# The order of a slot in a cross-attention and feed-forward kernel: the next Q ahead of the value products, the maxima taken out behind them

## The chip, the cores and the metric

The kernel runs on one core of a Trainium2 chip. The metric is the device time of one execution in microseconds (us), taken as the median of several runs. Five engines work beside each other, each in the order of its own program: TensorE (PE), VectorE (DVE), ScalarE (ACT), GpSimd (POOL), and SyncE (SP), which issues the transfers. They meet only at semaphores: an engine that waits at one holds up everything behind it in its own program.

## The reference

```python
x = x + xattn(layernorm(x), ctx, ctx, mask, Wq, bq, Wk, bk, Wv, bv, Wo, bo)   # 16 heads of 32
x = x + ffn(layernorm(x), w_gate, w_up, w_down)

q = heads(query @ Wq + bq) / sqrt(32); k = heads(key @ Wk + bk); v = heads(value @ Wv + bv)
scores = where(mask == 0, -1e20, einsum('bhqd,bhkd->bhqk', q, k))
out = einsum('bhqk,bhkd->bhqd', softmax(scores), v) @ Wo + bo

# ffn: activations rounded to 8 bits per row, weights rounded to -1, 0, 1 by their mean absolute value
gate = silu(bitlinear(x, w_gate)); up = bitlinear(x, w_up); ffn = bitlinear(gate * up, w_down)
```

x has 8 batches of 512 rows of 512, the context 120 rows per batch, the inner width of the feed-forward is 2048.

## The kernel before

The attention comes first, in 32 slots: slot s is batch s // 4 and a group of four heads s % 4. The feed-forward follows in 32 tiles of 128 rows. Projections of the attention run in three products of split numbers (high and low halves, called `_hi` and `_lo`), so nearly every result that PE leaves in a bank is read twice: ACT rounds the high half out, then DVE subtracts it for the low half.

The order of the work is written by hand, once for each engine, in a function `slot(s)` of each of the five programs (SP line 423, POOL 615, PE 787, ACT 1008, DVE 1265). On PE a slot is made of these steps:

- `head_scores(s)` (line 702): scores of four heads, in four banks SC, each head on 32 rows of the array. The first product of a head waits until the exponentials of slot s - 1 have read that head's bank (`probs_out`).
- `turn_x(s + 5)` (658): a tile of normalized x, transposed into the bank PJ. ACT (`turned_x`, 920) and DVE (`split_x`, 1121) take it out as `xn_hi` and `xn_lo`. The tile was normalized by DVE's `norm1` (1105) and POOL's `rstd1_of` and `norm1_apply` (525, 533).
- from slot 5 on `project_o(s - 5)` (754): the output projection of a tile of an earlier batch, in the bank OX. It waits for `v_out`, DVE's reading of OX for the slot before. Its last third reads `att_lo`.
- `turn_max(s)` (720): the column maxima that DVE found (`maxima`, 1148) are transposed; DVE reduces them (`split_max`, 1159) and POOL spreads them (`spread_max`, 559).
- `value_product(s - 1)` (737): the value products of the slot before into PV, and their denominators into DEN. DVE then makes the attention (`attention_out`, 1172), ACT rounds it (`high_att`, 946), POOL takes the low half (`low_att`, 551).
- `project_q(s + 1)` (681): twelve products of 512 columns into PJ (OX before slot 5). ACT and DVE take it out (`projected_q`, `split_q`).
- `take_max(s)` (729): subtracts the maxima from the scores, four products. Only then can ACT's `exponentials(s)` (955) run.
- `project_kv(s + 2)` (667): K and V. ACT (`projected_k`, 928) and DVE (`split_k`, `value_bias`, 1134 and 1141) take them out of OX.

From slot 5 on the first third of `project_q` stands ahead of `take_max` and the other two thirds behind it. DVE goes through a slot as maxima, split_x, split_max, first_sum (the residual sum, 1188), attention_out, norm1, split_q, split_k, value_bias. In slots 0 to 5 ACT also sums the absolute values of the feed-forward's weights (`sum_abs`, 915), 24 chunks, four a slot, from four buffers `w_abs` that SP fills again as they come free; in slot 7 PE adds these sums up in PJ and waits for DVE to have read them. In slots 28 to 31 DVE and POOL begin with the feed-forward's normalization (`norm2`, `step_of`, `norm2_root`, `norm2_apply`).

Of the kernel before, what the change touches and what calls it, by code (L numbers as in the profile page):

```python
# [124 lines left out]
def build(nc, x, ctx_t, mask_row, wq, wk, wv, wo, bq, bk, bv, bo, w_all, out):  # L125
    with ExitStack() as stack:
# [396 lines left out]
        def _(pool):  # L523
# [84 lines left out]
            nc.gpsimd.tensor_scalar(bq_sb[:], bq_sb[:], DH ** -0.5, 0.0, ALU.mult, ALU.add).then_inc(setup_pool, 1)  # L608
            rstd1_of(2)
            rstd1_of(3)  # L610
            for n in (4, 5, 6):
                rstd1_of(n)
                norm1_apply(n)

            def slot(s):
                spread_max(s)
                if 1 <= s < 5:
                    low_wo(s - 1)
                if 4 <= s < 31:
# [12 lines left out]
                if s + 7 < NS:  # L632
                    rstd1_of(s + 7)
                    norm1_apply(s + 7)

# [21 lines left out]
        def _(pe):  # L657
# [62 lines left out]
            def turn_max(s):  # L720
                pe.wait_ge(part_out, (s + 1) * (HG + 1))
                if s >= 2:
                    pe.wait_ge(den_step, (s - 2) * 4 + 1)
                elif s == 0:
                    pe.wait_ge(q_lo_out, 1)
                nc.tensor.transpose(DEN[:, 0:P], part[:].rearrange("p h r j -> p (h r j)"), ident[:])\
                    .then_inc(max_turned, 1)

# [58 lines left out]
            def slot(s):  # L787
                head_scores(s)
                if s == 7:
                    pe.wait_ge(w_abs_out, CHUNKS)  # L790
                    nc.tensor.matmul(PJ[:, 0:CHUNKS], ones[:], w_sums[:], start=True, stop=True).then_inc(w_sum, 1)
                    pe.wait_ge(w_step, 1)
                if s < 5:
                    pe.wait_ge(v_out, s + 1)
                    project_q(s + 1, OX)
                if s + 5 < NS:
                    if s == 0:
                        pe.wait_ge(xn_lo_out, 5)
                    elif s <= 5:
                        pe.wait_ge(v_out, s + 2)  # L800
                    turn_x(s + 5, PJ)
                if s >= 5:
                    pe.wait_ge(v_out, min(s + 2, NS))
                    if s == 31:
                        pe.wait_ge(x1_out, 27)
                    project_o(s - 5 if s < 31 else 27, OX)
                turn_max(s)
                if s > 0:
                    value_product(s - 1)
                if s < 5:  # L810
                    take_max(s)
                if s + 5 < NS:
                    pe.wait_ge(xn_lo_out, s + 6)
                if 5 <= s < NS - 1:
                    project_q(s + 1, PJ, 0, 1)
                if s >= 5:
                    take_max(s)
                if 5 <= s < NS - 1:
                    project_q(s + 1, PJ, 1, 3)
                if s + 2 < NS:  # L820
                    if s >= 5:
                        pe.wait_ge(x1_out, s - 4)
                    project_kv(s + 2, OX if s >= 5 else PJ)
                if s == 30:
                    pe.wait_ge(x1_out, 26)
                    project_o(26, OX)

            for s in range(NS):
                slot(s)

            def gate_up(t, u, four, pair=None):
# [82 lines left out]
        def _(act):  # L914
# [86 lines left out]
            projected_q(0, DEN)  # L1001
            projected_k(0, OX)
            projected_k(1, PV)
            turned_x(4, PJ)
            high_wq(2)
            high_wq(3)

            def slot(s):
                if s >= 5 and s + 5 < NS:
                    turned_x(s + 5, PJ)  # L1010
                if 4 * s < CHUNKS:
                    sum_abs(4 * s)
                    sum_abs(4 * s + 1)
                if s < 5:
                    projected_q(s + 1, OX)
                    turned_x(s + 5, PJ)
                if 4 * s < CHUNKS:
                    sum_abs(4 * s + 2)
                if 0 <= s - 8 < CHUNKS:
                    ternary(s - 8)  # L1020
                exponentials(s)
                if 5 <= s < NS - 1:
                    projected_q(s + 1, PJ)
                if s > 0:
                    high_att(s - 1)
                if 1 <= s < 5:
                    high_wo(s - 1)
                if s + 2 < NS:
                    projected_k(s + 2, OX if s >= 5 else PJ)
# [74 lines left out]
        def _(dve):  # L1104
# [154 lines left out]
            norm1(5)  # L1259
            split_k(1, PV)  # L1260
            value_bias(1, PV)
            split_x(4, PJ)
            norm1(6)

            def slot(s):
                if s == 31:
                    first_sum(26, OX)
                maxima(s)
                if s == 7:

                    dve.wait_ge(w_sum, 1)
                    nc.vector.tensor_reduce(w_mean[:], PJ[:, 0:CHUNKS].rearrange("p (w n) -> p w n", w=3),
                                            AX_X, ALU.add).then_inc(w_step, 1)
                    dve.wait_ge(w_step, 1)
                    nc.vector.tensor_scalar(w_mean[:], w_mean[:], 1.0 / (F * D), Q_EPS, ALU.mult, ALU.max)\
                        .then_inc(w_step, 1)
                    dve.wait_ge(w_step, 2)
                    nc.vector.reciprocal(w_scale[:], w_mean[:]).then_inc(w_step, 1)
# [6 lines left out]
                if s == 0:  # L1285
                    low_wq(2)
                    low_wq(3)
# [19 lines left out]
            for s in range(NS):  # L1307
                slot(s)

            def hidden(t, u, two, where=None):  # L1310
# [115 lines left out]
```

## Time and profile before

| | |
|---|---|
| median of three runs | 749.01 us (747.11 to 750.24) |
| the profiled execution's own time | 747.75 us |
| its span from first to last instruction | 746.0 us, mean granted clock 0.997 |
| busy PE, DVE, ACT, POOL | 724.4 us (97%), 571.2 (77%), 488.9 (66%), 300.5 (40%) |
| the attention's slots, then the feed-forward | up to about 392 us, then the rest |

The span is what the trace covers; the time of an execution is 1.75 us longer. Where PE is busy nearly all the time, the end is set by what PE does, how long it takes over it, and the few places where it waits. Busy time of the others matters only where one of them makes PE wait.

### The profile page before, as it was taken

To read this page: it belongs to the slowest core of one execution; us is meant where nothing else is said; L and a number is where in the kernel's file an instruction comes from. 1 tells how busy PE (TensorE), PEld (TensorE's weight loads), DVE (VectorE), ACT (ScalarE), POOL (GpSimd) and SP (SyncE) were. 2 spreads that over 40 slices of the span, in tenths; PEclk is the share of its full clock that TensorE was granted. 3 is DMA by queue.
4 is the path that set the end of the run, shared out by engine and by line. 5 is a ranking of instruction groups with operands and counts; after the bars stand their busy time and mean duration, and the time that the engine had idled before them with its cause. 6 is when DMAs were issued, how large, how long until landed. Compare 5 with 4: busy or idle time off the path is not lost.

```text
span 746.0 us, 13496 instructions
## 1 busy us (share of the span) xinstructions
PE 724.4 (97%) x4182; PEld 416.1 (56%) x4182; DVE 571.2 (77%) x1235; ACT 488.9 (66%) x680; POOL 300.5 (40%) x340
## 2 busy tenths in 40 slices
PE   8898989999999999999999999999999999999997
PEld 7565666767676676766655444444444444444443
DVE  6687767787777778766776688888888888888874
ACT  3688435556555555655554678888788777887873
POOL 4555736555454655532665122333223332233300
PEclk9999999999999999999999999999999999999999
DMA  9967342534444353437277356555565555555552
GB/s 313 367 217 283 112 133 95 170 119 149 134 134 155 115 170 103 137 113 270 100 242 251 99 114 155 150 139 127 128 154 147 138 126 130 152 145 142 128 99 81
DMA packets 126790, 116.32 MB, mean 156 GB/s; under 512 B 87967, under 2 KB 88991, under 8 KB 126743
## 3 DMA queue, kind: packets, MB, share of 16 engines
q1 hardware_dynamic: 126455, 115.72, 52.5%
q8 instruction: 26, 0.43, 0.2%
q14 instruction: 21, 0.17, 0.1%
q10 hardware_dynamic: 288, 0.00, 0.0%
HBM read 72.18 MB, written 23.07 MB: 128 GB/s over the span
## 4 chain that ended last, share of the span: by engine, by line
PE 81%; POOL 5%; ACT 4%; issue 4%; DVE 4%; DMA 3%; SPq 0%; POOLq 0%; DVEq 0%; ACTq 0%
PE bank L859 13%; PE bank L764 12%; PE bank L843 12%; PE bank L845 12%; PE bank L697 11%; PE bank L744 4%; PE bank L712 3%; PE bank L748 3%; PE bank L674 3%; PE bank L677 3%; DMA w_abs<-in_w_all 3%; PE bank L664 2%; PE bank L733 2%; ACT hid L1049 1%; ACT gate L1042 1%
## 5 line engine op out<-in xcount | busy, mean ns | idle before, releaser
L843 PE MATMUL bank<-w_tern,xq_b 128*128 128x512 bf16 x512 | 194.0, 379 | 3.3 <-DVE hid L1316 2.2
L845 PE MATMUL bank<-w_tern,xq_b 128*128 128x512 bf16 x512 | 194.0, 379 | 0.0
L960 ACT ACTIVATE probs<-bank 128x512 f32<-128x512 f32 x128 | 66.1, 603 | 108.5 <-PE bank L733 108.4
L859 PE MATMUL bank<-w_tern,hid_t 128*128 128x512 bf16 x512 | 129.8, 379 | 0.0
L1042 ACT ACTIVATE gate<-bank,s_gu 128x512 f32<-128x512 f32 x128 | 86.5, 677 | 54.1 <-PE bank L845 53.7
L1316 DVE TENSOR_TENSOR hid<-bank,gate 128x512 f32<-128x512 f32 x128 | 88.1, 688 | 37.6 <-ACT gate L1042 35.1
L572 POOL TENSOR_TENSOR ve<-mv,consts 128x1 f32<-128x1 f32 x32 | 6.1, 191 | 214.8 <-DVE mv L1202 214.8
L1319 DVE TENSOR_REDUCE hmax<-hid 128x1 f32<-128x512 f32 x128 | 87.8, 686 | 4.4
L843 PEld LDWEIGHTS bank<-w_tern,xq_b 128*128 128x128 bf16 x512 | 50.0, 98 | 69.8 <-issue 12.3
L1049 ACT ACTIVATE hid<-hid,consts,hq 128x1024 f32<-128x1024 f32 x62 | 76.6, 1235 | 13.7 <-DVE hq L1333 13.7
L1153 DVE TRANSPOSE_TENSOR_REDUCE part<-bank 128x16 f32<-128x512 f32 x128 | 80.2, 684 | 6.5 <-PE bank L716 6.5
L859 PEld LDWEIGHTS bank<-w_tern,hid_t 128*128 128x128 bf16 x512 | 50.1, 98 | 60.2
L845 PEld LDWEIGHTS bank<-w_tern,xq_b 128*128 128x128 bf16 x512 | 50.1, 98 | 57.0
L556 POOL TENSOR_TENSOR att_lo<-rden,att_hi 128x512 fp32r<-128x512 f32 x32 | 41.3, 1291 | 83.2 <-ACT att_hi L953 83.2
L1057 ACT ACTIVATE hid_q<-hid,consts 128x1024 bf16<-128x1024 f32 x62 | 71.2, 1148 | 2.5
L580 POOL TENSOR_SCALAR z<-xl,mv,rstd 128x512 f32<-128x512 f32 x32 | 66.6, 2082 | 0.1
L536 POOL TENSOR_SCALAR x_in<-x_in,mv,rstd 128x512 f32<-128x512 f32 x28 | 58.3, 2082 | 2.9
L566 POOL TENSOR_TENSOR spread<-mm,near 128x512 fp32r<-128x512 f32 x32 | 33.5, 1048 | 64.4 <-DVE mm L1169 64.4
L925 ACT ACTIVATE xn_hi<-bank 128x512 fp32r<-128x512 f32 x32 | 19.2, 600 | 38.5 <-PE bank L664 38.5
L1130 DVE SCALAR_TENSOR_TENSOR q_lo<-bank,bq_sb,q_hi 128x512 fp32r<-128x512 f32 x32 | 24.0, 749 | 25.9 <-ACT q_hi L939 25.8
L544 POOL TENSOR_TENSOR x_res<-x_res,bo_sb 128x512 f32<-128x512 f32 x32 | 40.9, 1284 | 0.0
L697 PE MATMUL bank<-xn_hi,wq_hi 128*128 128x512 f32 x128 | 38.9, 426 | 0.3 <-ACT xn_hi L925 0.3
(112 smaller groups left out, 1282.3 us busy)
## 6 DMA issues: line engine op xcount, KB each, us to landing
w_abs<-in_w_all SPq DMA_DIRECT2D x24, 512.0 KB, 5.9
w_raw<-in_w_all SPq DMA_DIRECT2D x24, 512.0 KB, 5.2
x_in<-in_x SPq DMA_DIRECT2D x32, 256.0 KB, 3.2
x_res<-in_x SPq DMA_DIRECT2D x32, 256.0 KB, 3.2
x_d<-x SPq DMA_DIRECT2D x32, 256.0 KB, 2.1
xl<-x_d SPq DMA_DIRECT2D x32, 256.0 KB, 2.7
x_b<-x_d SPq DMA_DIRECT2D x32, 256.0 KB, 3.1
out_y<-y_out SPq DMA_DIRECT2D x32, 256.0 KB, 2.0
```

Of the source, the lines that this page charges most:

```text
L580: nc.gpsimd.tensor_scalar(z[:, two, :], xl[:, four, :], mv2[:, four, 0:1], rstd2[:, four:four + 1], ALU.subtract, ALU.mult).then_inc(z_out, 1)
L697: mm_ = nc.tensor.matmul(where[:], w_part[:, m, c, :], x_part[b % 2][:, c, :], start=(k == 0 and c == 0), stop=(k == 2 and c == KC - 1))
L764: mm_ = nc.tensor.matmul(where[:], a_part[:, b % 2, m, j * P:(j + 1) * P], w_part[:, m, :], start=(k == 0), stop=(k == len(O_PARTS) - 1))
L843: nc.tensor.matmul(gates[:], xq_b[:, four, c, :], w_tern[:, unit_place(u), c, :], start=(c == 0), stop=(c == KC - 1))
L845: mm_ = nc.tensor.matmul(ups[:], xq_b[:, four, c, :], w_tern[:, unit_place(FU + u), c, :], start=(c == 0), stop=(c == KC - 1))
L859: mm_ = nc.tensor.matmul(YB[two][:], hid_t[:, four, quarter * KC + c, :], w_tern[:, unit_place(2 * FU + quarter), c, :], start=(quarter == ...
L1042: nc.scalar.activation(gate[:, u % 2, :], (where or GB[u % 2])[:], ACT.Silu, scale=s_gu[:, four, 0:1])\
L1049: nc.scalar.activation(hid[:, two, cols], hid[:, two, cols], ACT.Identity, scale=hq[:, two:two + 1], bias=consts[:, 5:6]).then_inc(hid_rou ...
L1057: nc.scalar.activation(hid_q[:, two, cols], hid[:, two, cols], ACT.Identity, bias=consts[:, 2:3]).then_inc(hid_cast, 1)
L1153: nc.vector.tensor_reduce(part[:, hl, 0, :], SC[hl][:].rearrange("p (j r) -> p j r", r=32), AX_X, ALU.max, apply_transpose=True).then_inc( ...
L1316: nc.vector.tensor_tensor(hid[:, two, cols], (where or UB[u % 2])[:], gate[:, u % 2, :], ALU.mult)\
L1319: nc.vector.tensor_reduce(hmax4[:, two, u:u + 1], hid[:, two, cols], AX_X, ALU.max, apply_absolute_value=True).then_inc(hid_max, 1)
```

## The change

PE's slots are written as three functions now: one for slot 0, one for slots 1 to 4, one from slot 5 on.

- From slot 5 on all of `project_q(s + 1)` stands right behind `turn_max(s)`, ahead of `value_product(s - 1)`; `take_max(s)` stands behind the value products, and `project_kv(s + 2)` comes last.
- In slots 1 to 4 the order is scores, Q, x's turn, maxima turned, value products, maxima taken out, K and V, as before, with other waits; in slot 1 tile 5 of x is turned as well, into PV. In slot 0 tile 4 is turned behind Q instead of ahead of the scores, and K and V of slot 2 come ahead of the maxima, into PV.
- ACT rounds Q ahead of the exponentials. Its sums of weights of slots 0 and 1 stand behind the exponentials. `high_wo` begins in slot 0.
- DVE has `norm1` and `split_q` ahead of `attention_out` from slot 5 on; below that `norm1(s + 6)` behind it. POOL normalizes tile s + 6 in slots 0 to 5 ahead of `low_att`, instead of tile s + 7 behind it.
- In slot 7 the sum of weights moves from the slot's head into the bank DEN behind the maxima; it waits until DVE has read the denominators.

SP's program is the same.

```diff
 # POOL
-            for n in (4, 5, 6):
+            for n in (4, 5):
                 rstd1_of(n)
                 norm1_apply(n)
...
                 if 1 <= s < 5:
                     low_wo(s - 1)
+                if s <= 5:
+                    rstd1_of(s + 6)
+                    norm1_apply(s + 6)
...
-                if s + 7 < NS:
+                if 5 <= s < NS - 7:
                     rstd1_of(s + 7)
                     norm1_apply(s + 7)
 # PE
-            turn_x(4, PJ)
...
+            def first_slot():
+                head_scores(0)
+                pe.wait_ge(v_out, 1)
+                project_q(1, OX)
+                turn_x(4, PJ)
+                turn_max(0)
+                pe.wait_ge(v_out, 2)
+                project_kv(2, PV)
+                take_max(0)
+            def early_slot(s):
+                head_scores(s)
+                if s == 1:
+                    pe.wait_ge(v_out, 3)
+                    turn_x(5, PV)
+                    pe.wait_ge(xn_lo_out, 5)
+                pe.wait_ge(q_lo_out, s + 1)
+                project_q(s + 1, OX)
+                pe.wait_ge(v_out, s + 2)
+                turn_x(s + 5, PJ)
+                turn_max(s)
+                if s == 1:
+                    pe.wait_ge(xn_lo_out, 6)
+                value_product(s - 1)
+                take_max(s)
+                pe.wait_ge(xn_lo_out, s + 6)
+                project_kv(s + 2, PJ)
             def slot(s):
...
                 turn_max(s)
-                if s > 0:
-                    value_product(s - 1)
-                if s < 5:
-                    take_max(s)
                 if s + 5 < NS:
                     pe.wait_ge(xn_lo_out, s + 6)
-                if 5 <= s < NS - 1:
-                    project_q(s + 1, PJ, 0, 1)
-                if s >= 5:
-                    take_max(s)
-                if 5 <= s < NS - 1:
-                    project_q(s + 1, PJ, 1, 3)
+                if s < NS - 1:
+                    project_q(s + 1, PJ)
+                value_product(s - 1)
+                take_max(s)
+                if s == 7:
+                    pe.wait_ge(w_abs_out, CHUNKS)
+                    pe.wait_ge(den_step, (s - 1) * 4 + 1)
+                    nc.tensor.matmul(DEN[:, 0:CHUNKS], ones[:], w_sums[:], start=True, stop=True).then_inc(w_sum, 1)
 # ACT
+                if s == 0:
+                    projected_q(1, OX)
+                    turned_x(4, PJ)
+                    projected_k(2, PV)
+                if s == 1:
+                    turned_x(5, PV)
+                if 2 <= s < CHUNKS // 4:
                     sum_abs(4 * s)
                     sum_abs(4 * s + 1)
...
-                exponentials(s)
                 if 5 <= s < NS - 1:
                     projected_q(s + 1, PJ)
+                exponentials(s)
...
+                if s < 2:
+                    for n in range(4 * s, 4 * s + 3):
+                        sum_abs(n)
+                if s < 4:
+                    high_wo(s)
 # DVE
+                if s == 5:
+                    norm1(11)
                 if s >= 5:
                     first_sum(s - 5 if s < 31 else 27, OX)
-                if s > 0:
-                    attention_out(s - 1)
+                if 5 <= s < NS - 7:
+                    norm1(s + 7)
+                if 5 <= s < NS - 1:
+                    split_q(s + 1, PJ)
+                attention_out(s - 1)
...
-                if s + 7 < NS:
-                    norm1(s + 7)
-                if 5 <= s < NS - 1:
-                    split_q(s + 1, PJ)
+                if s < 5:
+                    norm1(s + 6)
+                if s == 7:
+                    sum_weights()
```

PE, slot 6, from x's turn to the slot's end, before (line 697 is Q, 744 and 748 the value products and denominators, 733 the maxima, 674 and 677 K and V):

```order
L664 MATMUL bank<-ident,x_in 128x128 x4
L764 MATMUL bank<-wo_hi,att_hi 128x512 x4
L764 MATMUL bank<-wo_lo,att_hi 128x512 x4
L764 MATMUL bank<-wo_hi,att_lo 128x512 x4
L726 MATMUL bank<-ident,part 128x128
L744 MATMUL bank<-probs,v_sb 32x512 x4
L748 MATMUL bank<-probs,ones 32x512 x4
L697 MATMUL bank<-xn_hi_56,wq_hi 128x512 x4
L733 MATMUL bank<-spread,pick 128x512 x4
L697 MATMUL bank<-xn_hi_56,wq_lo 128x512 x4
L697 MATMUL bank<-xn_lo_57,wq_hi 128x512 x4
L674 MATMUL bank<-ctx_sb,wk_sb 128x120 x4
```

The same place of the change:

```order
L667 MATMUL bank<-ident,x_in 128x128 x4
L769 MATMUL bank<-wo_hi,att_hi 128x512 x4
L769 MATMUL bank<-wo_lo,att_hi 128x512 x4
L769 MATMUL bank<-wo_hi,att_lo 128x512 x4
L731 MATMUL bank<-ident,part 128x128
L700 MATMUL bank<-xn_hi_56,wq_hi 128x512 x4
L700 MATMUL bank<-xn_hi_56,wq_lo 128x512 x4
L700 MATMUL bank<-xn_lo_57,wq_hi 128x512 x4
L749 MATMUL bank<-probs,v_sb 32x512 x4
L753 MATMUL bank<-probs,ones 32x512 x4
L738 MATMUL bank<-spread,pick 128x512 x4
L677 MATMUL bank<-ctx_sb,wk_sb 128x120 x4
```

Q stands in one piece ahead of the value products, and nothing but the maxima and K and V stands behind the denominators.

DVE, a slot past 5, from the residual sum to the next slot's copy of the maxima, in the change (1228 is first_sum, 1146 and 1148 norm1, 1165 split_q, 1211 to 1221 attention_out, 1171 and 1180 split_k and value_bias, 1188 and 1192 maxima):

```order
L1228 TENSOR_TENSOR x_83<-bank,x_res 128x512
L1146 BN_STATS stat_111<-x_in 128x6
L1148 BN_AGGR mv_112<-stat_111 128x2
L1165 SCALAR_TENSOR_TENSOR q_lo<-bank,bq_sb,q_hi 128x512
L1211 TENSOR_REDUCE rden_73<-bank 128x16
L1214 RECIPROCAL rden_73<-rden_73 128x16
L1218 STREAM_TRANSPOSE rden<-rden_73 128x512
L1221 TENSOR_TENSOR rden<-bank,rden 128x512
L1171 SCALAR_TENSOR_TENSOR k_lo<-bank,bk_sb,k_hi 128x120
L1180 TENSOR_TENSOR v_sb<-bank,bv_sb 120x128
L1188 TENSOR_REDUCE part<-bank 128x16 x4
L1192 COPY part<-part 128x4x16
```

The attention, which stood ahead of norm1 and split_q, is now the last work ahead of split_k.

ACT, from slot 0's exponentials to slot 2's Q, in the change (985 are exponentials, 942 sums of weights, 969 Wo, 950 x, 964 Q):

```order
L985 ACTIVATE probs<-bank 128x512 x4
L942 ACTIVATE w_abs,w_sums<-w_abs 128x1024 x3
L969 ACTIVATE wo_hi<-wo_sb 128x512
L942 ACTIVATE w_abs,w_sums<-w_abs 128x1024
L950 ACTIVATE xn_hi_56<-bank 128x4x128
L964 ACTIVATE q_hi<-bank,bq_sb 128x512
L950 ACTIVATE xn_hi_56<-bank 128x4x128
L985 ACTIVATE probs<-bank 128x512 x4
L957 ACTIVATE k_hi<-bank,bk_sb 128x120
L978 ACTIVATE att_hi<-rden 128x512
L942 ACTIVATE w_abs,w_sums<-w_abs 128x1024 x3
L969 ACTIVATE wo_hi<-wo_sb 128x512
```

Wo's first chunk now stands ahead of tile 5 of x; behind the last row three more sums follow ahead of Q of slot 3, six between two sets of exponentials, where there were three.

## Rows read from the trace of the kernel before

**Rows 1.** PE's waits over the whole execution: what waited, for whom; us, times, longest
```profile
PE bank L733 <- POOL spread L566: 5.3, 6, 2.0
PE bank L664 <- DVE w_mean L1272: 2.6, 1, 2.6
PE bank L664 <- POOL x_in L536: 1.9, 1, 1.9
```
**Rows 2.** PE in order of time, slots 8 and 9: start us, us, engine, line, operation
```profile
113.83 1.18 PE L764 MATMUL bank<-wo_hi,att_hi 128*128 128x512 f32 x4
...
116.71 0.27 PE L726 MATMUL bank<-ident,part 128*128 128x128 f32 x1
116.92 1.07 PE L744 MATMUL bank<-probs,v_sb 120*32 120x512 f32 x8
117.80 1.04 PE L748 MATMUL bank<-probs,ones 120*32 120x512 f32 x8
...
128.74 1.06 PE L744 MATMUL bank<-probs,v_sb 120*32 120x512 f32 x8
```
**Rows 3.** DVE in order of time, slot 8
```profile
116.09 0.20 DVE L1157 COPY part<-part 128x64 f32<-128x64 f32 x1
116.20 0.68 DVE L1125 TENSOR_TENSOR xn_lo<-bank,xn_hi 128x512 fp32r<-128x512 f32 x1
...
118.91 0.72 DVE L1176 TRANSPOSE_TENSOR_REDUCE rden<-bank 128x16 f32<-128x512 f32 x1 [0.49 <-PE bank L748]
...
120.69 0.69 DVE L1186 TENSOR_TENSOR rden<-bank,rden 128x512 f32<-128x512 f32 x1
```
**Rows 4.** DVE in order of time, end of slot 1 and head of slot 2
```profile
42.56 0.34 DVE L1136 SCALAR_TENSOR_TENSOR k_lo<-bank,bk_sb,k_hi 128x120 fp32r<-128x120 f32 x1 [0.65 <-ACT k_hi L932]
42.82 0.28 DVE L1145 TENSOR_TENSOR v_sb<-bank,bv_sb 120x128 f32<-120x128 f32 x1
43.02 2.50 DVE L1153 TRANSPOSE_TENSOR_REDUCE part<-bank 128x16 f32<-128x512 f32 x4
```
**Rows 5.** ACT in order of time, the same place
```profile
41.12 0.63 ACT L953 ACTIVATE att_hi<-rden 128x512 fp32r<-128x512 f32 x1 [0.38 <-DVE rden L1186]
41.66 0.61 ACT L944 ACTIVATE wo_hi<-wo_sb 128x512 fp32r<-128x512 f32 x1
42.18 0.34 ACT L932 ACTIVATE k_hi<-bank,bk_sb 128x120 fp32r<-128x120 f32 x1
42.43 1.05 ACT L917 ACTIVATE w_abs<-w_abs 128x1024 f32<-128x1024 f32 x1
```
**Rows 6.** PE in order of time, from slot 2's maxima to slot 3's Q
```profile
48.98 0.50 PE L733 MATMUL bank<-spread,pick 32*128 32x512 f32 x4 [0.97 <-POOL spread L566]
...
52.74 1.19 PE L697 MATMUL bank<-xn_hi,wq_hi 128*128 128x512 f32 x4
...
55.61 0.60 PE L664 MATMUL bank<-ident,x_in 128*128 128x128 f32 x4
```
**Rows 7.** The tile wo_sb: its issue on SP and the time to its landing
```profile
L430 SPq DMA_DIRECT2D wo_sb<-in_wo x1: 434/434/434, 21.4 to 21.4; - x1
...
DMA to landing us min/median/max: 11.1/11.1/11.1
```
**Rows 8.** DVE's first norm2 and POOL's att_lo behind it, slot 28, in order of time
```profile
357.37 0.68 DVE L1199 BATCH_NORM_STATS2 stat<-xl 128x6 f32<-128x512 f32 x1
...
361.34 1.30 POOL L556 TENSOR_TENSOR att_lo<-rden,att_hi 128x512 fp32r<-128x512 f32 x1
```
**Rows 9.** POOL and DVE beside each other, slots 2 and 5, in order of time
```profile
45.82 2.08 POOL L536 TENSOR_SCALAR x_in<-x_in,mv,rstd 128x512 f32<-128x512 f32 x1
46.73 0.25 DVE L1169 SCALAR_TENSOR_TENSOR mm<-m_all,is_low,m_hi 128x32 fp32r<-128x32 f32 x1
...
75.82 1.28 POOL L556 TENSOR_TENSOR att_lo<-rden,att_hi 128x512 fp32r<-128x512 f32 x1
76.53 0.62 DVE L1157 COPY part<-part 128x64 f32<-128x64 f32 x1
```

More of the change, by code:

```diff
@@ L725, in turn_max @@
                     pe.wait_ge(q_lo_out, 1)
+                if s == 8:
+                    pe.wait_ge(w_step, 1)
                 nc.tensor.transpose(DEN[:, 0:P], part[:].rearrange("p h r j -> p (h r j)"), ident[:])\
@@ L787, in slot @@
             def slot(s):
+                t = s - 5 if s < 31 else 27
                 head_scores(s)
+                if s + 5 < NS:
+                    if s == 5:
+                        pe.wait_ge(v_out, s + 2)
+                    turn_x(s + 5, PJ)
+                pe.wait_ge(v_out, min(s + 2, NS))
+                if s == 31:
+                    pe.wait_ge(x1_out, 27)
+                project_o(t, OX)
+                turn_max(s)
+                if s + 5 < NS:
+                    pe.wait_ge(xn_lo_out, s + 6)
@@ L789, in slot @@
+                if s < NS - 1:
+                    project_q(s + 1, PJ)
+                value_product(s - 1)
+                take_max(s)
                 if s == 7:
                     pe.wait_ge(w_abs_out, CHUNKS)
-                    nc.tensor.matmul(PJ[:, 0:CHUNKS], ones[:], w_sums[:], start=True, stop=True).then_inc(w_sum, 1)
-                    pe.wait_ge(w_step, 1)
-                if s < 5:
[L794 to L801, printed above, removed]
@@ L824, in slot @@
+                    project_kv(s + 2, OX)
                 if s == 30:
@@ L826, in slot @@
                     project_o(26, OX)
-            for s in range(NS):
+            first_slot()
+            for s in range(1, 5):
+                early_slot(s)
+            for s in range(5, NS):
                 slot(s)
@@ L1010, in slot @@
                     turned_x(s + 5, PJ)
-                if 4 * s < CHUNKS:
+                if s == 0:
[5 more added lines that the diff above has]
+                if 2 <= s < CHUNKS // 4:
                     sum_abs(4 * s)
                     sum_abs(4 * s + 1)
-                if s < 5:
+                if 1 <= s < 5:
                     projected_q(s + 1, OX)
                     turned_x(s + 5, PJ)
-                if 4 * s < CHUNKS:
+                if 2 <= s < CHUNKS // 4:
                     sum_abs(4 * s + 2)
@@ L1020, in slot @@
                     ternary(s - 8)
-                exponentials(s)
                 if 5 <= s < NS - 1:
                     projected_q(s + 1, PJ)
+                exponentials(s)
+                if 1 <= s < 5:
+                    projected_k(s + 2, PJ)
                 if s > 0:
                     high_att(s - 1)
[L1026 to L1029, printed above, removed]
+                if s < 2:
[3 more added lines that the diff above has]
+                    high_wo(s)
+                if 5 <= s < NS - 2:
+                    projected_k(s + 2, OX)
                 if s >= 29:
@@ L1261, in _, with first_slot, sum_weights @@
             value_bias(1, PV)
-            split_x(4, PJ)
-            norm1(6)
+            def first_slot():
+                maxima(0)
+                split_max(0)
+                split_q(1, OX)
+                split_x(4, PJ)
+                split_k(2, PV)
+                value_bias(2, PV)
+                norm1(6)
+                low_wq(2)
+                low_wq(3)
+            def sum_weights():
+                dve.wait_ge(w_sum, 1)
+                nc.vector.tensor_reduce(w_mean[:], DEN[:, 0:CHUNKS].rearrange("p (w n) -> p w n", w=3),
+                                        AX_X, ALU.add).then_inc(w_step, 1)
+                dve.wait_ge(w_step, 1)
+                nc.vector.tensor_scalar(w_mean[:], w_mean[:], 1.0 / (F * D), Q_EPS, ALU.mult, ALU.max)\
+                    .then_inc(w_step, 1)
+                dve.wait_ge(w_step, 2)
+                nc.vector.reciprocal(w_scale[:], w_mean[:]).then_inc(w_step, 1)
             def slot(s):
@@ L1268, in slot @@
                 maxima(s)
[L1269 to L1278, printed above, removed]
+                if s == 1:
+                    split_x(5, PV)
                 if s >= 5 and s + 5 < NS:
@@ L1305, in slot @@
                     value_bias(s + 2, where)
-            for s in range(NS):
+            first_slot()
+            for s in range(1, NS):
                 slot(s)
```

18 lines of the change are left out of this document (2 added, 16 removed).

## The prediction

> **What bounds the kernel now.** Read the page's busy line first: PE is at 97%, so the end moves with PE. The table of PE's waits comes next. Of all its waiting, the change goes at three entries [rows 1]: 5.3 us for POOL's spread maxima, in slots 0 to 4 (a sixth time, in slot 31, stays), 2.6 us for the sum of weights in slot 7, and 1.9 us for the first x tile that POOL normalizes. Together 9.8 us, all of it ahead of slot 8. Then PE in order of time [rows 2]: from slot 8 to slot 9 the value products come 11.82 us apart, and from slot 8 to slot 26 PE waits for nothing. Such a slot can only get shorter by less work or less switching on PE, and it gets longer as soon as a loop through other engines takes more than 11.82 us. So I cost the change in three stretches: the slots up to 8, the steady slots 9 to 26, and the last ones.
>
> **The steady slots.** PE's work is the same there, but Q now stands between turn_max and the value products, and DVE's attention for these products falls at the slot's end. I follow one loop from Q's start to the next Q's start.
>
> - Q takes 2.87 us in one piece (52.74 to 55.61) [rows 6]; with the switch to the value products' form of the array I take 2.9. Value products 0.88 [rows 2], so the denominators start at 3.78.
> - DVE starts on them 1.11 later and its last attention operation ends 1.78 + 0.69 after that [rows 2, 3]: 7.36.
> - ACT rounds the attention, and only then K, which stands behind it in ACT's program: 0.54 from one to the next, 0.38 from K's start to DVE's split_k [rows 5, 4]: 8.28.
> - split_k and value_bias take 0.46 together until DVE is free for the next slot's maxima [rows 4]: 8.74. Maxima 2.50, copy 0.14 to the next start (0.11, and a little for the hand-over), split_x 0.68 [rows 3, 4]: 12.06.
> - PE's next Q waits for split_x (it writes the same bank): with some 0.05 for each of two hand-overs that the rows don't contain, 12.16.
>
> Before, none of this closed a loop: the value products stood first, and the attention had Q's and K's time as cover. That cover is gone. Two other loops say nearly the same. The value rows gate the next output projection: 1.11 + 2.47 + 0.54 + 0.38 + 0.26 + 0.28 and hand-overs is 5.14 from denominators to projection, which takes 2.88, turn_max 0.21, Q 2.9, value products 0.88: 12.01. And on PE itself the scores now follow K and V directly behind the maxima, and wait for the exponentials, as the early slots show: 3.76 from the maxima to the end of the scores [rows 6]; with some 0.9 for the denominators, 0.4 for x's turn, and the same rest it is 11.9 to 12.0. Three paths between 11.9 and 12.16; the longest counts. I take 12.16, 0.34 above 11.82, 19 times (slot 6, and slots 8 to 26): **+6.5 us**, with 0.1 and 0.4 a slot as ends, 2 to 8 us. The one gain on PE, two switches less between forms of the array, is inside the 11.9 and lost behind the other two loops.
>
> **Up to slot 8.** The 9.8 us of waits go. What comes for them, each worked out from rows:
>
> - Tile 5 of x is rounded on ACT behind Wo's first chunk and a sum. Wo lands at 21.4 + 11.1 = 32.5 [rows 7]; then 0.52 + 1.05 on ACT [rows 5], an estimated 0.6 there for x from the 0.63 of att_hi, and 0.68 on DVE: that puts the value products of slot 0 at 35.4. By the same durations through slots 0 and 1 PE would be there at about 32.6 (an estimate). New wait 2.6, from 0 (Wo lands before 29.6) to 3.5.
> - Six sums now stand between the exponentials of slot 1 and Q of slot 3: with K, attention and Wo 7.6 us, tile 7's low half at 9.5 behind the exponentials, where PE wants it at 7.0 (1.2 to the end of the scores, Q, two turns, value products, maxima). New wait 2.5; the chunks must also land after the buffers come free, one sum apart, so I take 3.2, of 2.5 to 4.5.
> - Tile 10 of x is normalized one slot later. Its statistics start when the attention is nearly through, 1.11 + 1.78 + 0.6 (an estimate from the last one's own 0.69) = 3.5 behind the denominators, and POOL's three operations end 3.97 behind their start (the like chain of [rows 8]): 7.5. Slot 5's turn comes straight behind the scores, 0.9 for the denominators + 3.76 = 4.7: PE waits 2.7 at least, for POOL. In slots 1 to 4 Q's 2.9 lie between, and the tile is just in time.
> - The sum of weights in slot 7 waits for DVE's reading of the denominators, 1.11 + 0.72, where PE is free after 1.4, and delays K and V: 0.8.
>
> That is 9.3 given back, **-0.5 us** in all. The ends are -5 (the transfers come early) and +3. PE's new idle spells of 2.5 to 3 us could also lower its granted clock for a while, which is inside the +3. SP's program is the same; in it the load of tile 8 of x waits for the turn of tile 4, some 2 us later now, and Wo stands behind it, in a line of transfers that is full then anyway: nothing.
>
> **The last slots.** From slot 27 x's turn is missing and the slot before is some 0.4 shorter, while the loop through the value rows still asks for 12.0: 0.55 a slot, four times, 2.2. In slot 28 POOL makes the feed-forward's first tile ahead of att_lo: 3.97 + 1.30 from DVE's norm2 [rows 8], that is 8.8 behind the denominators, and the output projection of slot 29 reads it in its last third, at 5.14 + 1.9 = 7.1: PE waits 1.7. In slots 29 and 30 step_of (about 1 us on DVE, an estimate from its 0.69 for 512 columns and two small operations) stands ahead of the value rows and of the residual sum that the next projection needs: 0.8 each. **+5.5 us**, from 2 to 7.
>
> **The sum**: -0.5 + 6.5 + 5.5 = +11.5, on the profiled execution's 747.75: 759.3. The median of the runs is 1.3 above that execution, so I forecast **760 us**, slower by 1.5%; this case's own range is 752 to 767.
>
> **Rivals.**
>
> 1. *A lock makes the loop longer.* DVE's copy of the maxima took 0.62 instead of 0.20 once, and ended 0.05 behind POOL's att_lo, in whose time it had begun [rows 9]. In the new order the copy falls into POOL's norm1_apply (att_lo starts some 8.0 behind Q, norm1_apply 2.2 later, an estimate from att_lo's 1.30 and two small operations, and takes 2.08, so 10.2 to 12.3; the copy is due at 11.3). If that holds the copy too, split_x ends at 13.0 and the slot costs 0.85 more: 19 times, 16 us, 776. For it speaks the one long copy; against it mm, also DVE work on this memory, 0.25 long in the midst of a norm1_apply [rows 9]. The Trainium skill, page SBUF — State Buffer, section "Who interferes with whom", says that a DVE copy in its two-port mode, and a DVE instruction with two SBUF inputs, contend with GpSimd for a shared port pair, and that whoever issues first holds it for the whole instruction. By that rule mm should have been held up as well; the row shows that it wasn't, and the measurement decides for this POOL operation.
> 2. *The early slots give everything, and the rest costs little* (faster): one mechanism, the transfers of Wo and of the weights land before ACT comes to them, and ACT's sums run in PE's cover. Then only slot 5's 2.7 and slot 7's 0.8 are given back: -6.3, and with the low ends 2 and 2 behind slot 8 it is about 745. It decides at Wo: landing before 29.6. Against it: 32.5 [rows 7].
> 3. *Nothing to measure*: early gains of 5 and later losses of 5 cancel, 749.
>
> **How the numbers follow.** Forecast 0.55, lock 0.18, early gains 0.14, nothing 0.13. About 0.5% (3.7 us) is what a measurement can tell from no change. Faster takes rival 2 nearly alone: 0.12. Within: rival 3 and its neighbours: 0.14. Slower: 0.74. The range is 744 to 778: it takes in the forecast's ends, rival 3, the upper half of rival 2 and the lock's price with a little more; what is left out is a full lock with high ends and early gains beyond the waits' half.
>
> **What would show it.** Right: in the changed trace the value products of slots 9 to 26 are 12.1 to 12.2 apart and PE's waits show Q behind xn_lo, some 0.1 to 0.2 each slot, or the output projection behind v_sb; PE waits once for POOL's x_in at the head of slot 5 (2.7), once for att_lo near slot 29 (1.7), and for xn_lo in slots 1 and 2. The waits of [rows 1] for spread and w_mean are gone. Wrong: steady slots of 11.8 or less with no wait in them (then DVE's chain is shorter than I make it), copies of 1 us and slots of 13 (the lock), or slots 1 to 4 without waits.

## The result and the profile after

The median is 762.72 us (761.28 to 766.93, five runs) against 749.01 before; the ratio on record, over all the runs and not of the two medians, is 1.0199, with a 95% interval of 1.0172 to 1.0225. Called "A" below is the changed kernel, "B" the kernel before. The forecast was 760, in a range of 744 to 778. The profiled execution of the changed kernel is its longest: 766.93 us, span 765.1, mean granted clock 0.987. The others have 0.989 to 0.996 and 761.3 to 763.2. This matters below.

PE's waits over the whole execution of the changed kernel; the columns are those of [rows 1]:

```profile
PE bank L677 <- DVE xn_lo L1160: 2.7, 1, 2.7
PE bank L667 <- POOL x_in L536: 2.7, 1, 2.7
...
PE bank L715 <- DVE k_lo L1171: 2.0, 1, 2.0
PE bank L769 <- DVE v_sb L1180: 2.0, 4, 1.0
PE bank L769 <- ACT att_hi L978: 1.6, 1, 1.6
PE bank L769 <- POOL att_lo L556: 1.5, 1, 1.5
PE bank L738 <- POOL spread L566: 1.4, 6, 0.5
PE bank L731 <- DVE part L1192: 1.0, 2, 0.5
PE bank L715 <- ACT probs L985: 0.8, 1, 0.8
...
PE bank L842 <- DVE rden L1211: 0.5, 1, 0.5
```

The waits of [rows 1] have shrunk as the edit intends: spread from 5.3 to 1.4, the mean's 2.6 to 0.5 (line 842). K's wait for tile 7 (line 677), the wait for tile 10 (667) and those for the value rows and the low half in the last slots (769) are new. So is the wait of slot 0's scores for K's low half (line 715), 2.0 in this execution and none in `early_alone`, which has the same slots 0 to 4. Between 15 and 120 us, PE's waits add up to 10.9 us, and to 11.1 in the kernel before. So the changed early slots wait as much as the old ones.

Where the 19.1 us between the two spans are, by the start of the scores (line 715, before 712):

| | before | after | difference |
|---|---|---|---|
| up to slot 8 | 112.28 | 120.07 | +7.8 |
| slots 8 to 27 | 224.71 | 231.39 | +6.7 |
| slot 27 to the end | 409.0 | 413.6 | +4.6 |

The two last rows are the forecast's terms. The first is not a wait. The windows of the changed kernel around two of its waits show what it is. Each line has a stretch of time and its length, the busy time of PE, of its weight loads, of DVE, ACT and POOL (with the number of instructions), then PE's granted clock as a share of full speed, DMA's share and GB/s:

```profile
45.00:50.00 5.00, 4.45 (x30) 2.21 (x28) 3.41 (x7) 4.26 (x9) 3.65 (x3) 1.00 0.86 235
50.00:55.00 5.00, 2.14 (x11) 1.83 (x12) 2.31 (x5) 4.63 (x10) 1.31 (x2) 0.75 1.01 373
55.00:60.00 5.00, 5.00 (x28) 3.83 (x28) 3.44 (x8) 3.40 (x8) 2.58 (x3) 0.50 0.45 180
60.00:65.00 5.00, 5.00 (x24) 3.47 (x26) 2.48 (x7) 2.88 (x7) 1.51 (x2) 0.73 0.84 270
80.00:85.00 5.00, 2.32 (x11) 1.84 (x9) 4.45 (x7) 2.04 (x4) 4.88 (x4) 0.82 0.80 262
85.00:90.00 5.00, 5.00 (x21) 3.99 (x20) 1.96 (x7) 2.48 (x6) 1.35 (x3) 0.84 0.06 19
```

PE has 2.74 us of idle time up to 53.36 and 2.68 up to 82.90, and in both places its clock falls to half (1.2 instead of 2.4 GHz): from 52 to 63 us, beginning within the first idle spell, and from 83 to 87. A third fall lies at 31.5 to 35.5, where the last wait in the table, 0.8 for the exponentials, ended at 29.71. Taken in windows of half a microsecond, (1 - clock) times length, these falls are worth 8.5 us (an estimate, which takes all of that time as PE's work). The fall at 21.5 to 25.5, 1.7 us, is in both kernels.

The loop of a steady slot, in the chain of work that ended last, slots 18 and 19 of the changed kernel (start us, us, what):

```profile
246.68 3.02 PE bank L700 x12
249.69 0.99 PE bank L749 x8
250.69 0.90 PE bank L753 x8
...
251.61 0.73 DVE rden L1211
...
252.36 0.27 DVE rden L1214
...
252.65 0.72 DVE rden L1218
...
253.40 0.70 DVE rden L1221
...
254.23 0.43 issue
254.66 0.35 ACT k_hi L957
...
255.29 0.28 DVE v_sb L1180
255.57 2.43 DVE part L1188 x4
...
258.03 0.19 DVE part L1192
258.22 0.61 DVE xn_lo L1160
...
258.87 0.50 PE bank L700
```

From Q to Q, 246.68 to 258.87: 12.19 us, through the stations that the forecast named. The table of PE's waits doesn't list Q's wait for split_x, but the starts show it: Q begins 0.32 behind the maxima's turn, where B's next product begins 0.20 behind it. In the kernel before, the chain stays on PE in these slots.

### The profile page after: what moved, and what is told of

It is laid out like the page before. It is cut to its first block, busy times and chain, and to the rows that moved or that the text cites. A ratio compares the mean times of both kernels' runs of the same rounds, so it can differ in the third digit from the quotient of the medians.

```text
span 765.1 us, 13496 instructions
## 1 busy us (share of the span) xinstructions
PE 738.5 (97%) x4182; PEld 426.3 (56%) x4182; DVE 573.0 (75%) x1235; ACT 490.0 (64%) x680; POOL 301.2 (39%) x340
## 4 chain that ended last, share of the span: by engine, by line
PE 62%; DVE 22%; issue 6%; ACT 5%; POOL 2%; DMA 2%; ACTq 0%; POOLq 0%; DVEq 0%
PE bank L884 12%; PE bank L700 12%; PE bank L868 11%; PE bank L870 11%; DVE part L1188 7%; PE bank L769 4%; PE bank L749 4%; PE bank L753 3%; DVE rden L1211 3%; DVE rden L1218 3%; DVE rden L1221 2%; DVE xn_lo L1160 2%; ACT hid L1084 1%; ACT gate L1077 1%; DMA x_in<-in_x 1%
## 5 line engine op out<-in xcount | busy, mean ns | idle before, releaser
L1084 ACT ACTIVATE hid<-hid,consts,hq 128x1024 f32<-128x1024 f32 x62 | 76.6, 1235 | 13.7 <-DVE hq L1383 13.7
L964 ACT ACTIVATE q_hi<-bank,bq_sb 128x512 fp32r<-128x512 f32 x32 | 21.9, 685 | 95.5 <-PE bank L700 95.5
L1092 ACT ACTIVATE hid_q<-hid,consts 128x1024 bf16<-128x1024 f32 x62 | 71.2, 1148 | 2.5
L769 PE MATMUL bank<-wo_hi,att_hi 128*128 128x512 f32 x128 | 38.8, 425 | 4.1 <-DVE v_sb L1180 2.0
```

The lines of the kernel that those rows point to most:

```text
L769: mm_ = nc.tensor.matmul(where[:], a_part[:, b % 2, m, j * P:(j + 1) * P], w_part[:, m, :], start=(k == 0), stop=(k == len(O_PARTS) - 1))
L1084: nc.scalar.activation(hid[:, two, cols], hid[:, two, cols], ACT.Identity, scale=hq[:, two:two + 1], bias=consts[:, 5:6]).then_inc(hid_rou ...
L1092: nc.scalar.activation(hid_q[:, two, cols], hid[:, two, cols], ACT.Identity, bias=consts[:, 2:3]).then_inc(hid_cast, 1)
```

## The experiments

All times are medians, and the ratios are against runs of the kernel before on the same chip (749.6 to 750.1 there; A's own 762.72 stood beside 749.01). In the edits, `...` stands for lines left out.

**The two halves of the change.** `steady_alone` is B with A's order in slots from 5 on; `early_alone` is A with B's order there.

```diff
 # steady_alone, against B (PE; ACT and DVE as in the change)
...
-                    project_q(s + 1, PJ, 0, 1)
+                    project_q(s + 1, PJ)
                 if s >= 5:
+                    value_product(s - 1)
                     take_max(s)
-                if 5 <= s < NS - 1:
-                    project_q(s + 1, PJ, 1, 3)
 # early_alone, against A (PE; ACT and DVE likewise)
+                value_product(s - 1)
...
-                    project_q(s + 1, PJ)
-                value_product(s - 1)
+                    project_q(s + 1, PJ, 0, 1)
                 take_max(s)
+                if s < NS - 1:
+                    project_q(s + 1, PJ, 1, 3)
```

> The order of the slots from 5 on alone, all else as in the kernel before. Loop theory (the attention at the slot's end closes a loop of 12.2 us through DVE and ACT): slots 8 to 26 are 12.20 us apart, +0.37 over 19 slots, and the last slots give 4.6 more, so about +11.6 against the kernel before (759 to 761), with the waits up to slot 8 as they were (about 11 us) and the mean granted clock as before (0.996 to 0.997). Rival, early theory (most of the loss comes from the changed slots 0 to 4 and the clock there): the slots from 8 on lengthen only in the company of the early change, and the time is 749 to 754.

762.39 us (ratio 1.0169, 1.0143 to 1.0195). The value products are 12.20 apart in slots 8 to 26. This half alone costs +12.8, nearly all of what the whole change does (13.7 between the medians): the early theory falls. The mean clocks, 0.991 to 0.998, are not the 0.996 to 0.997 that was expected, but B's runs beside it have 0.990 to 0.998, so the clock doesn't explain the difference.

> The change's slots 0 to 4 and its place for the sum of weights, with the slots from 5 on in the order of the kernel before. Loop theory with a clock term: slots 8 to 26 are 11.83 us apart again, the last slots as before, the waits up to slot 8 add up to about 11 us, as many as before, and what is left over the kernel before is the granted clock's: 749 to 755, more where the mean clock is lower (0.996: 749; 0.989: 754). Rival, order theory (the early order costs work on PE, whatever the clock): 755 or more at a mean clock of 0.995 or higher.

749.83 us (ratio 1.0006, 0.9991 to 1.0021), steady slots 11.83. The early half gains nothing and loses nothing. One wait that the forecast named, and that A's profile does not have (there the clock falls in front of it), is seen here, in PE's order of time:

```profile
34.87 1.06 PE L749 MATMUL bank<-probs,v_sb 120*32 120x512 f32 x8 [2.28 <-DVE xn_lo L1162]
```

The value products of slot 0 wait for tile 5's low half; Wo's first chunk is rounded at 31.94, when it lands.

**Which loop sets the steady slot.** Three edits to A, from slot 5 on:

```diff
 # k_first (ACT)
+                if 5 <= s < NS - 2:
+                    projected_k(s + 2, OX)
                 if s > 0:
                     high_att(s - 1)
...
-                if 5 <= s < NS - 2:
-                    projected_k(s + 2, OX)
 # max_first (PE; k_and_max_first has both edits)
                     project_q(s + 1, PJ)
+                take_max(s)
                 value_product(s - 1)
-                take_max(s)
```

> The changed kernel with ACT rounding K ahead of the attention from slot 5 on. Loop theory (DVE and ACT): the 0.54 us that K stands behind the attention on ACT leaves the loop, which falls from 12.20 to 11.66; then the scores' wait for the exponentials (0.24 a slot more than in the kernel before) is the longest, and slots 9 to 26 are 12.05 to 12.10 apart; with the waits for the value rows in the last slots gone too, 2 to 4 us faster than the changed kernel, 758.5 to 760.5. Rival, PE theory (the new order itself costs PE 0.37 a slot, in the scores and in Q): slots stay at 12.20. Rival, single-loop theory (nothing else is long): 11.84.

760.1 us; slots of 12.06 to 12.10, so 0.13 shorter and not 0.54. With ACT's 0.54 out of the loop, the chain of work that ended last stays on PE in these slots, and the slot stops at the scores' wait for the exponentials. PE theory and single-loop theory fall. In PE's order of time the value products stand at:

```profile
243.27 1.06 PE L749 MATMUL bank<-probs,v_sb 120*32 120x512 f32 x8
255.33 1.07 PE L749 MATMUL bank<-probs,v_sb 120*32 120x512 f32 x8
```

> The changed kernel with the maxima taken out between Q and the value products from slot 5 on. Loop theory: the 0.44 us of the maxima now lie inside the loop from Q over the value products, the attention and K to the next Q: slots of 12.60 to 12.65, +8 us, 770 to 772. Rival, exponentials theory (the scores' wait for the exponentials, which start earlier here, is what makes a slot 12.20): slots of 11.85 to 11.95, 755 to 757. PE theory: 12.20, no change.

779.03 us; slots of 12.64 to 12.69:

```profile
249.84 1.07 PE L749 MATMUL bank<-probs,v_sb 120*32 120x512 f32 x8
262.53 1.06 PE L749 MATMUL bank<-probs,v_sb 120*32 120x512 f32 x8
```

The same four products, 0.44 long, lengthen the slot by their length when they stand inside the loop, and the exponentials theory falls. The time grew by 16, of which the 18 slots explain 8.5. The last slots grow as well, and in the profiled execution the clock falls three times there where A's holds (397 to 401, 417 to 421 and 431 to 435 us, 5.1 us together, again an estimate); the forecast of 770 to 772 had neither.

> Both edits together. Loop theory: 12.64 less 0.54, slots of 12.08 to 12.12, 758 to 761. Exponentials theory: as the maxima alone, 11.85 to 11.95. PE theory: 12.20.

771.39 us; slots of 12.22 to 12.27, not 12.08 to 12.12: no theory's number. The trace suggests why. The exponentials write the tile that the value products and denominators read, so they can't start before these are through, however early the maxima are taken out. The first exponential starts 0.2 behind the denominators here (263.95, where PE goes on to the next work at 263.75), in A 0.52 (264.19 and 263.67). But the scores of the next slot start 0.44 sooner behind the denominators than in A, as the maxima no longer stand between. So the scores wait longer until the exponentials have read the last head: 1.49 from scores to x's turn, against 1.38 in A and 1.14 in B. The early maxima were expected to ease this second loop, and it became the longest. No run tests this reading by itself.

**A cost put into the loop.** POOL's addition of the output bias starts as the third maximum is found, in slots 8 to 23 of A, instead of behind the spread maxima:

```diff
-                if 4 <= s < 31:
+                if 4 <= s < 31 and not 9 <= s < NS - 7:
                     residual(s - 4)
...
                     rstd1_of(s + 7)
+                    if 8 <= s < NS - 8:
+                        pool.wait_ge(part_out, (s + 1) * (HG + 1) + 3)
+                        residual(s - 3)
                     norm1_apply(s + 7)
```

> The changed kernel with POOL's addition of the output bias (two inputs from memory, 1.29 us) started when the third of four maxima is found, in slots 8 to 23, so that it covers DVE's copy of the maxima. Lock theory, as refined by the traces (POOL's operations of two tensors hold up this copy until they end, its normalization of a tile does not): the copy lasts 0.7 to 0.8 instead of 0.20 in these 16 slots, and as the copy lies in the loop, slots of 12.70 to 12.80 there, +8 to +10 us. Rival (no lock, the long copies have another cause): copy 0.20, slots 12.20, no change in time. A copy of 0.7 with slots of 12.20 would speak against the loop theory.

773.41 us; slots of 12.80 to 12.84 in these sixteen, 12.20 behind them, and PE's waits for the copy and for split_x in the table (3.7 and 4.3 us). POOL and DVE in order of time:

```profile
258.86 1.29 POOL L544 TENSOR_TENSOR x_res<-x_res,bo_sb 128x512 f32<-128x512 f32 x1 [0.58 <-DVE part L1191]
...
259.41 0.79 DVE L1195 COPY part<-part 128x64 f32<-128x64 f32 x1
```

The copy ends at 260.20, some 0.05 behind POOL's addition. What it is held up by, 0.6, is what the slot grows by.

**The early waits and the clock.** `early_mended` takes two waits out of A:

```diff
 # ACT, slot 2
-                if 2 <= s < CHUNKS // 4:
+                if 3 <= s < CHUNKS // 4:
                     sum_abs(4 * s)
                     sum_abs(4 * s + 1)
                 if 1 <= s < 5:
                     projected_q(s + 1, OX)
                     turned_x(s + 5, PJ)
+                if s == 2:
+                    sum_abs(4 * s)
+                    sum_abs(4 * s + 1)
 # DVE, slot 4
+                if s == 4:
+                    norm1(s + 6)
                 attention_out(s - 1)
...
-                if s < 5:
+                if s < 4:
                     norm1(s + 6)
```

> The changed kernel with two of its early waits taken away: in slot 2 ACT's two sums of weights stand behind Q and x, and in slot 4 DVE's statistics of tile 10 stand ahead of the attention. Clock theory (PE's idle spells of 2.7 us at 50.6 and 80.2 are what let the granted clock fall at 52 and 83): both waits go (-5.4 us), the clock holds in both places, the mean clock rises to 0.994 or more, and the median falls by 5.4 to 10 us against the changed kernel, to 753 to 757. Rival, hand-on theory (the next buffer is just as late): other waits of 2 us or more take their place and the time is 760 or more. Rival, chance theory (the clock falls whatever PE did before): -5.4 at most with a clock of 0.991 or lower, 756 to 759.

757.62 us, 5.1 below A's 762.72, at a clock of 0.995 to 0.998. Tile 10's wait falls to 0.5 and the clock holds behind it; K's wait for tile 7 goes, but 1.0 us of waiting for the exponentials comes 2.5 us earlier in its place, and the clock falls there too (53 to 57). So the clock theory holds for slot 5 and is not refuted for slot 2; that other waits would take over was partly so. The time alone decides nothing: it lies just above the clock theory's 757 and within the chance theory's 756 to 759, but not at the clock of 0.991 or lower that the chance theory asked for.

`sum_moved_alone` is B with nothing but the sum of weights moved:

```diff
...
                     project_q(s + 1, PJ, 1, 3)
+                if s == 7:
+                    pe.wait_ge(w_abs_out, CHUNKS)
+                    pe.wait_ge(den_step, (s - 1) * 4 + 1)
+                    nc.tensor.matmul(DEN[:, 0:CHUNKS], ones[:], w_sums[:], start=True, stop=True).then_inc(w_sum, 1)
...
```

> The kernel before with nothing but the sum of weights moved behind slot 7's maxima, into the bank of the denominators. Theory: the wait of 2.6 us for the mean at the head of slot 7 goes, and as Q stands between the denominators and the sum there, PE does not wait there anew (below 0.3 us): -2.3 to -2.6, 746 to 747. Rival (DVE, which waits for the sum ahead of K's low half, hands the wait on to slot 8): a new wait of 1 us or more in slot 7 or 8, 748 to 749.

744.09 us, ratio 0.9927 (0.9908 to 0.9946): 5.5 below B, twice what the wait is worth. Its five runs have a clock of 0.998 to 1.0, B's beside them 0.990 to 0.998. `busy_wait` asks where the second half came from. It is B with idle products in that wait:

```diff
                     nc.tensor.matmul(PJ[:, 0:CHUNKS], ones[:], w_sums[:], start=True, stop=True).then_inc(w_sum, 1)
+                    pe.wait_ge(den_step, (s - 1) * 4)
+                    keep_busy(11)
                     pe.wait_ge(w_step, 1)
```

> The kernel before with eleven idle products (transposes of the identity into the value bank, about 2.4 us) in the place in slot 7 where PE otherwise waits 2.6 us for the mean. The wait for DVE stays as long as it is, so no work gets earlier. Clock theory (PE's idle spell in slot 7 makes the granted clock fall in many of the runs): the runs' mean clock rises from 0.990 to 0.998 to 0.997 or more in all, and the median falls by 2 to 3 us, to 746.5 to 748. Rival, chance theory (the clock falls as often whatever PE does there): no change, 749 to 750. Rival, hand-over theory (what the move of the sum alone gained beyond its 2.6 us came from work that got earlier): no change either, with a clock that may rise.

747.55 us, ratio 0.9972 (0.9957 to 0.9987), clock 0.995 to 1.0: 2.6 us gained by work of no use. Slot 7's value products come 14.84 behind slot 6's as in B (90.25 to 105.09), so nothing got earlier. The same stretch in `steady_alone`, which keeps B's wait there, and in `busy_wait`:

```profile
99.00:103.00 4.00, 1.28 (x8) 1.15 (x7) 3.40 (x10) 0.00 (x0) 3.68 (x4) 0.72 0.00 0
103.00:107.00 4.00, 4.00 (x12) 3.14 (x11) 0.69 (x1) 0.60 (x1) 0.00 (x0) 0.50 0.00 0
```

```profile
99.00:103.00 4.00, 3.93 (x29) 3.50 (x28) 2.93 (x8) 0.60 (x1) 1.89 (x1) 1.00 0.00 0
103.00:107.00 4.00, 4.00 (x26) 1.96 (x25) 1.85 (x6) 0.00 (x0) 1.37 (x2) 1.00 0.00 0
```

PE stood idle for 2.7 us in the first, and its clock is 1.2 GHz for some 7 us behind that; in the second it was busy, and the clock stays. The wait does not always end so: in B's profiled execution the clock held behind it, without idle products. So the two profiles alone show no cause; the medians and mean clocks of the runs (12 against 23) do, and by them the chance theory and the hand-over theory fall for this place.

**The last slots**, and what is the best to be had:

```diff
 # late_mended, against A (POOL, then DVE)
+                if s > 0:
+                    low_att(s - 1)
                 if s >= 28:
                     norm2_root(Lin(s - 28), s - 28)
...
                     split_k(s + 2, where)
                     value_bias(s + 2, where)
+                if s >= 28:
+                    norm2(Lin(s - 28), s - 28)
...
+                if s >= 29:
+                    step_of(Lin(s - 29), s - 29, (s - 29) % 2)
```

> The changed kernel with two moves in slots 28 to 31: POOL takes the attention's low half ahead of the feed-forward's tile, and DVE does the feed-forward's statistics and steps behind K's low half and the value rows. Theory: the wait of 1.5 for the low half in slot 29 goes, the 1.0 for the value rows in slot 30 becomes 0.3; -2.0 to -2.5, 760 to 761. Rival (the feed-forward's first tile is then late by as much, and PE waits at its first product): no change, 762 to 763.

760.68 us (ratio 1.0145). The wait of 1.5 for the low half is gone and the value rows' longest is 0.3, as expected; but DVE, which now does the feed-forward's steps ahead of the maxima, makes PE wait 1.4 for these in slot 30. The time still came out as expected: the 1.6 for the last high half, behind the first products of the feed-forward, went too, which was not foreseen.

> The changed kernel with all mends that worked: both early ones, K ahead of the attention on ACT, and both late ones. If the terms add: 762.7 - 5.1 (early, measured) - 2.6 (K, measured) - 2.2 (late) = 752 to 754; slots 9 to 26 at 12.07. It stays behind the kernel before if the order from slot 5 on is what costs (19 slots of 0.24 are 4.6). Rival (the mends overlap): 755 to 758.

All mends together: 751.24 us, ratio 1.0011 (0.9995 to 1.0027), a little better than the sum of the terms. Slots of 12.06 to 12.12.

> The change's slots 0 to 4 with both early mends and its place for the sum of weights; slots from 5 on in the order of the kernel before. By the waits in the profiles: against the kernel before, the spread maxima give 3.9 and the mean 2.6, the value products' wait for tile 5 takes 2.3 and the scores' waits 1.8 back; so 4 to 6 us faster, 743 to 746, no better than the sum moved alone (744.1). Rival (the early order is worth its waits for the spread maxima as a whole): 740 to 742. Rival (the clock falls in slots 1 to 4 as often as in the early change alone): 747 to 749.

744.92 us, ratio 0.9936 (0.9914 to 0.9958). Its early slots are those of `all_mended`; the order from slot 5 on makes 6.3 us between the two, even with the mends. It is no better than `sum_moved_alone`, whose one edit gives the lowest median, 744.09.

## Why the prediction held, and where it missed

- **Steady slots, +6.5: right.** 12.16 was forecast, 12.20 measured, and 6.7 us from slot 8 to 27. The chain shows the loop station by station. Two edits moved the slot by what they put into the loop, +0.46 (`max_first`) and +0.62 (`pool_add`); the third, `k_first`, took 0.54 out and gained 0.13, up to the next loop, that of the exponentials, at 12.07 (forecast 11.9 to 12.0). `k_and_max_first`, with both edits, came out where no theory had it. The gain of 0.1 that the forecast gave PE for two switches less does not exist: the pieces of PE's slot without waits add up to 11.84 in A and 11.83 in B, since Q in one piece saves 0.11 and K behind the maxima costs 0.11. It was named as hidden, so it did not enter the sum.
- **Up to slot 8, -0.5: the waits add up to -0.2, in part by luck.** The four that were named are there, a little smaller: 2.3 for 2.6 (tile 5, in `early_alone`), 2.7 for 3.2 (six sums), 2.7 for 2.7 (tile 10), 0.5 for 0.8 (the sum). Two of these prices don't follow from the forecast's own figures: 35.4 less 32.6 is 2.8, not 2.6, and 1.11 + 0.72 less 1.4 is 0.4, not 0.8. The wait for the sums was forecast at Q of slot 3 and stands at K and V ahead of it, line 677, which wait for the same tile. Others were missed: in A's profile the wait for tile 5 is absent and 2.0 for K's low half in slot 0 stands in its place; 1.2 for the spread maxima are left, 0.8 for the exponentials and 1.0 for the maxima's turn come in. The half alone measured +0.2, clock included.
- **The clock was the term that was mis-sized.** The forecast put it "inside the +3". In A's profiled execution it is 8.5, and the stretch up to slot 8 came out at +7.8, beyond that end. This execution has the lowest mean clock of the five, and stands 4.2 above the median. B pays for its own 2.6 us wait in the same coin in many runs: `busy_wait` gives back 2.6 of the 5.5 us that the move of the sum gains alone. The forecast counted that move at the price of its wait. As the change makes new idle spells while it removes old ones, the two largely cancel in the median: at a mean clock of 0.991 A's median run loses 6.8 us, at 0.993, the median of B's runs beside the experiments, B loses 5.2 (estimates, (1 - clock) times the span). That the forecast came out within 2.7 us without this term is luck.
- **Last slots, +5.5: 4.6.** The value rows' loop was taken at 12.0 and is 11.84 to 11.88 where x's turn is missing, so 0.3 a slot instead of 0.55. The low half's wait is 1.5 (forecast 1.7), the value rows' in slot 30 1.0 (0.8).
- **Rival 1, the lock, fell, and its rule is narrower than it said.** In a steady slot of A the copy runs in the midst of norm1_apply and is not held:

```profile
257.01 2.08 POOL L536 TENSOR_SCALAR x_in<-x_in,mv,rstd 128x512 f32<-128x512 f32 x1
```

```profile
258.03 0.19 DVE L1192 COPY part<-part 128x64 f32<-128x64 f32 x1
...
379.33 1.26 DVE L1192 COPY part<-part 128x64 f32<-128x64 f32 x1
```

  The second copy, in slot 29, began 0.05 behind the start of POOL's att_lo (379.28, 1.26 long) and ended 0.05 behind its end. The Trainium skill, page SBUF — State Buffer, section "Who interferes with whom", lets whoever issues first hold the shared ports for the whole instruction, where a copy runs in its two-port mode. By that rule a copy in that mode should have been held in the first place too; the trace agrees for POOL's operations of two tensors (1.26 here, 0.79 in `pool_add`) and not for its operation of one tensor and two columns, and the measurement decides.
- **Rival 2** (early gains kept) fell with `early_alone`, at Wo's landing as it had said: 31.94, later than 29.6. **Rival 3** (no change) fell with the steady slots. Rival 2's own figures, -6.3 with 2 and 2 behind slot 8, add up to about 747, not 745.

What stays open: why the clock falls behind a given idle spell in one run and not in the next. Behind slot 5's wait of 2.7 it fell in the profiles of all seven kernels that have it, and in none of the three where it was mended to 0.5; behind slot 2's wait in six of seven, and, mended, in two of three, behind waits of 1.0 and 1.2 us. Each of these is one profile.

## What to carry to other kernels

Where PE is busy 97% of the time, cost a new order by walking the loops through the other engines from PE's operation back to itself; a station on an engine that is idle a third of the time (here 0.54 of ACT, standing ahead of K by program order alone) counts once it lies in the longest loop, but taking it out gains only as much as the next loop allows, here 0.13. An idle spell of PE may cost twice its length through the clock (here 5.5 for 2.6): compare the mean clocks of the runs, and try idle products in the wait before explaining the rest. An edit of several parts is worth trying apart: one small part of this one is a gain of 0.7%, covered here by a loss of 2%.

## What the runs showed of the hardware

The granted clock fell to 1.2 GHz for 3.5 to 11 us at or behind waits of PE of 2.7 us, in some profiles behind waits of 0.8 to 1.2 us (A at 31.5, `early_mended` at 53, `all_mended` at 54.5), and behind other such waits not at all. With idle products in place of a 2.6 us wait it stayed at 2.4 GHz in the profile, and the mean clocks of twelve runs were 0.995 to 1.0, beside 0.990 to 0.999 without them. A DVE copy of 64 columns lasted 0.19 in the midst of POOL's operation of one tensor with two columns (norm1_apply), and up to 1.26 beside POOL's operation of two tensors, until that ended.
